# One layer of a four-layer graph network: x and the bias are added on TensorE, ScalarE copies the result, VectorE keeps the statistics

## The chip, the cores and the metric

The kernel runs on 1 core of one Trainium2 chip. The metric is the device time of one execution in microseconds; the median of three runs is shown. Engines that matter are TensorE (PE, with its weight load PEld), VectorE (DVE), ScalarE (ACT), GpSimd (POOL, which issues gathers) and SyncE (SP, which issues loads and stores). They run side by side and meet only at semaphores.

## The reference

50000 nodes with 128 features each, 50000 edges sorted by destination, four layers. Each layer computes h = max(layernorm(x), 0), something from h and the edges, and adds it to x. The layer that is changed is the second:

```python
msg = x[src] * edge_weight[:, None]
agg = jax.ops.segment_sum(msg, dst, num_segments=num_nodes)
deg = jnp.maximum(jax.ops.segment_sum(jnp.ones_like(edge_weight), dst, num_segments=num_nodes), 1.0)
agg = agg / deg[:, None]
return x + alpha * (agg @ W.T + b)
```

There x is the normed h; the kernel carries r1, the residual x plus this layer's own h, so that the layer has to form x2 = r1 + alpha * b + agg @ (alpha * W.T) and from x2 the next normed h2 = max(layernorm(x2), 0). All of it is float32.

## The kernel before

The program is a sequence of phases: setup, route, enter, then the layers attend, weigh, norm, close and relate. Each phase has its own program for each engine and ends with a barrier of all engines. Only weigh is changed, and two instructions are added to the route phase.

Weigh goes over the nodes in 98 groups of 512 (4 tiles of 128), from the last nodes to the first. For every group the rows of h1 at the sources of its edges have to be summed. GpSimd gathers them, 128 edges a time, into a ring of 64 tiles (`weigh_ring`, L1395). The list of (edge tile, node tile) pairs is cut into 98 slices of eight pairs. For each slice VectorE makes eight 128x128 matrices with the edges' weights at their destinations (`weigh_pick`, L1422, after a copy of two columns of numbers, L1414), and TensorE multiplies them with the ring's tiles into one of four PSUM banks (`weigh_sums`, L1448). How many slices must be done before a group is complete is in a table; both engines read it and run a while loop, so that a lap has no slice, one, or several towards the end.

The order of the work is that of the code. Each engine runs one lap per group, eight laps to a turn of a hardware loop, and `t.at(lag)` in a lap is the work on the group that many laps back. In lap t:

- TensorE merges the slices, clears the bank of group t+3 (L1453) and so reports the sums of group t; transposes the scaled sums of t-1 (L1702, `weigh_paT`); and multiplies the transposed sums of t-2 with W1T, which is alpha * W.T (L2034, four 128x128 products into the bank `weigh_pv`, of which there are two). The last product reports `lin_done`.
- ScalarE scales the sums of t by 1/deg (L1738, `weigh_ag`), copies the transposed sums of t-1 out of PSUM (L2007, `weigh_agT`), and makes h2 of t-7 with the scales (L2014).
- VectorE makes the picks of the lap's slices, then for t-3 adds the bias to x (L1983), adds the product to it into `weigh_xo` (L1986), and takes the row statistics of it (L1709, L1712). Every fourth lap it works out the scales of four groups (L1719 to L1732, 13 small instructions).
- SyncE loads x of t (L1662) and stores xo and h of t-8 (L1671).

VectorE must not overwrite half a slice's picks before TensorE has used them, so it can be at most one slice ahead. In the listing, `done(eng, sem, g)` waits until the semaphore has counted group g, `ahead(eng, sem, g, k)` until it has counted group g-k, `landed` waits for a load and `drained` for a store.

Of the kernel before, what the change touches and what calls it, by code (L numbers as in the profile page):

```python
# [23 lines left out]
P = 128  # L24
D = 128
Q = 4
# [1097 lines left out]
def route_phase(nc, c, s):  # L1124
# [3 lines left out]
    with Phase(nc, "route") as ph:  # L1128
# [82 lines left out]
        def _(dve):  # L1211
            dve.memset(c["blank"][:, :], 0.0)
            dve.memset(c["one"][:, :], 1.0)
            dve.tensor_scalar(c["minus"][:, :], c["ident"][:, :], -1.0, None, ALU.mult)
# [709 lines left out]
def weigh_layer(nc, a, c, s):  # L1924


    with Phase(nc, "weigh") as ph:
# [22 lines left out]
        @block.sync  # L1950
        def _(sp):
            sp.wait_ge(blanked, 1)

            def body(t):
                if g := t.at(0):
                    ahead(sp, r_done, g, 4)
                    loaded.load(sp, x, s["r1"], g)
                if g := t.at(8):
                    done(sp, x_done, g)
                    done(sp, h_done, g)  # L1960
                    xo_stored.store(sp, s["x2"], xo, g)
                    h_stored.store(sp, s["h2"], h, g)
            laps(sp, body, DEPTH, 4)
            xo_stored.end(sp)
            h_stored.end(sp)
# [6 lines left out]
        def _(dve):  # L1972
# [3 lines left out]
            def body(t):  # L1976
                if g := t.at(0):
                    until(g)
                if g := t.at(3):
                    k, u = g.slot(8), g.slot(4)  # L1980
                    loaded.landed(dve, g)
                    xo_stored.drained(dve, g)
                    dve.tensor_tensor(x[:, u], x[:, u], over_q(c["ab"], P), ALU.add)  # L1983
                    dve.drain()
                    done(dve, lin_done, g)
                    dve.tensor_tensor(xo[:, k], q4(pv[g.slot(2)][:, :]), x[:, u], ALU.add).then_inc(r_done, 1)  # L1986
                    dve.drain()
                    row_statistics(dve, xo, k, sums, mv).then_inc(x_done, 1)
# [9 lines left out]
        def _(act):  # L1998
            def body(t):
# [4 lines left out]
                if g := t.at(1):  # L2004
                    done(act, agt_done, g)
                    ahead(act, lin_done, g, 2)
                    act.activation(agT[:, g.slot(2)], paT[g.slot(2)][:, :], ACT.Copy).then_inc(agT_done, 1)  # L2007
                if g := t.at(7):
# [11 lines left out]
        def _(te):  # L2020
            until = m.tensor_start(te)

            def body(t):
# [6 lines left out]
                if g := t.at(2):  # L2030
                    done(te, agT_done, g)
                    ahead(te, r_done, g, 2)
                    for q in range(Q):
                        last = te.matmul(pv[g.slot(2)][:, q * P:(q + 1) * P], agT[:, g.slot(2), q * P:(q + 1) * P],  # L2034
                                         c["W1T"][:, :], start=True, stop=True)
# [284 lines left out]
def build(nc, a, out):  # L2320
# [8 lines left out]
    with Phase(nc, "const") as ph:  # L2329
# [18 lines left out]
        c["one"] = ph.sb("one", [P, 1], BF16)  # L2348
        c["qidx"] = ph.sb("qidx", [P, ET], I32)
# [42 lines left out]
```

## Time and profile before

| | |
|---|---|
| median of 3 runs | 6071.48 us (6066.56 to 6072.24) |
| the profiled execution, whole | 6057.82 us |
| its span | 6056.1 us |
| busy: PE, DVE, ACT, POOL | 4411, 3464, 2394, 3488 us |
| weigh, from its first instruction to the last scales | 2348 to 3157 us |
| mean granted TensorE clock | 0.824 of full |

The profile is of one execution, and all rows are from it. Times in rows count from the start of its span. "Idle before" is the time an engine did nothing ahead of an instruction, with what ended it; "issue" there means that the trace shows nothing that it waited for. A f32 product of TensorE shows as two records, so x8 in a row are four products. The granted clock is given as a share of full speed, 1.0 for 2.4 GHz and 0.5 for 1.2 GHz.

### The profile page before, as it was taken

The page shows a single profiled execution, that of the slowest core. Times are in us where ns is not written, and L with a number is a line of the kernel's source. Part 1 is how long each engine was busy: PE and PEld are TensorE (multiplying, and loading weights), DVE is VectorE, ACT ScalarE, POOL GpSimd, SP SyncE. Part 2 cuts the span into 40 slices and gives each one's busy share as a digit, 9 for nine tenths or more (in the row PEclk, how much of TensorE's full clock was granted, in tenths as well). Part 3 has the DMA queues.
Part 4 walks back from the last instruction along what each step waited for, and adds up shares of the span by engine and source line. Part 5 has one row for each costly group of instructions (what it writes and reads, how often), then busy time and mean ns, then how long its engine had stood idle before and what let it go on. Part 6 is the DMA issues. An engine that isn't in the chain of part 4 may idle for free. (4 is left out here: it accounts for less than half of the span.)

```text
span 6056.1 us, 109515 instructions
## 1 busy us (share of the span) xinstructions
PE 4411.4 (73%) x20702; PEld 3139.7 (52%) x20703; DVE 3463.6 (57%) x11447; ACT 2393.6 (40%) x5908; POOL 3488.0 (58%) x3294
## 2 busy tenths in 40 slices
PE   1998467666677754566659999997555669888887
PEld 1888344444444443555546777775444535444444
DVE  4998155555555546666652333333666558777776
ACT  1999134444444434434333333332111124333343
POOL 2776684444567873433555222453646667777776
PEclk9999677777767656778779999998666679999898
DMA  4998444444444534544444444442655434444445
GB/s 84 323 329 289 101 97 113 111 104 100 110 112 116 117 77 119 143 123 132 126 124 137 123 127 123 133 125 77 143 112 130 103 79 129 119 118 117 115 110 104
DMA packets 949427, 783.23 MB, mean 129 GB/s; under 512 B 86768, under 2 KB 805645, under 8 KB 948974
## 3 DMA queue, kind: packets, MB, share of 16 engines
q1 hardware_dynamic: 795038, 568.31, 31.9%
q0 software_dynamic: 139104, 197.12, 15.0%
q10 hardware_dynamic: 14832, 13.51, 1.2%
q14 instruction: 382, 3.13, 0.2%
q8 instruction: 71, 1.16, 0.1%
HBM read 430.30 MB, written 359.82 MB: 130 GB/s over the span
## 5 line engine op out<-in xcount | busy, mean ns | idle before, releaser
L875 PE MATMUL relate_pm<-relate_mk,const_Wrel 128*128 128x512 f32 x1616 | 768.5, 632 | 33.9 <-DVE relate_mk L781 33.9
L1395 POOL DMA_INDIRECT norm_ring<-t_h,const_gidx x391 | 392.1, 1003 | 630.7 <-PE norm_sums L1448 461.2
L1517 POOL DMA_INDIRECT attend_ring<-t_node,const_gidx x392 | 399.4, 1019 | 510.6 <-PE attend_sums L1636 367.5
L1533 POOL DMA_INDIRECT attend_ring<-t_nodeq,const_qidx x392 | 623.9, 1592 | 119.5 <-issue 117.9
L1395 POOL DMA_INDIRECT weigh_ring<-t_h,const_gidx x391 | 379.2, 970 | 481.4 <-PE weigh_sums L1448 271.5
L738 POOL DMA_INDIRECT relate_got<-t_state,relate_gi x416 | 489.3, 1176 | 152.8 <-issue 124.6
L1395 POOL DMA_INDIRECT close_ring<-t_mix,const_gidx x391 | 392.4, 1003 | 304.8 <-PE close_sums L1448 118.1
L781 DVE SCALAR_TENSOR_TENSOR relate_mk<-relate_marks,relate_ehT 128x512 f32<-128x512 uint8 x808 | 501.9, 689 | 81.2 <-ACT relate_ehT L838 68.1
L875 PEld LDWEIGHTS relate_pm<-relate_mk,const_Wrel 128*128 128x128 f32 x1616 | 321.0, 204 | 413.0 <-issue 307.0
L1636 PE MATMUL attend_sums<-attend_ring,attend_pick 128*128 x1568 | 514.8, 491 | 0.1
L750 POOL DMA_INDIRECT t_sums<-relate_row,relate_si x392 | 436.9, 1115 | 126.5 <-issue 118.6
L1448 PE MATMUL close_sums<-close_ring,close_pick 128*128 x1568 | 322.0, 389 | 257.5 <-DVE close_pick L1426 171.3
L1448 PE MATMUL weigh_sums<-weigh_ring,weigh_pick 128*128 x1568 | 288.3, 357 | 302.9 <-DVE weigh_pick L1422 252.6
L1634 PE MATMUL attend_degrees<-const_one,attend_pick 128*128 128x1 bf16 x784 | 162.7, 207 | 451.3 <-issue 268.7
L1448 PEld LDWEIGHTS close_sums<-close_ring,close_pick 128*128 128x128 f32 x1568 | 297.6, 292 | 294.3 <-issue 294.3
L1636 PEld LDWEIGHTS attend_sums<-attend_ring,attend_pick 128*128 128x128 f32 x1568 | 424.4, 331 | 48.0
L1448 PEld LDWEIGHTS weigh_sums<-weigh_ring,weigh_pick 128*128 128x128 f32 x1568 | 264.0, 261 | 323.8 <-issue 322.2
L830 ACT ACTIVATE relate_act<-relate_got 128x128 f32<-128x128 f32 x412 | 169.7, 482 | 626.4 <-DMA relate_got<-t_state,relate_gi 621.4
L1634 PEld LDWEIGHTS attend_degrees<-const_one,attend_pick 128*128 128x128 bf16 x784 | 113.7, 145 | 475.5 <-issue 475.5
L2101 DVE COPY norm_agT<-norm_pT 128x512 f32<-128x512 f32 x98 | 67.8, 692 | 511.2 <-PE norm_pT L1702 511.0
L2165 PE MATMUL norm_po<-const_W,norm_fT 128*128 128x256 f32 x1568 | 354.5, 379 | 1.4 <-ACT norm_fT L2132 1.4
L2165 PEld LDWEIGHTS norm_po<-const_W,norm_fT 128*128 128x128 f32 x1568 | 297.8, 190 | 84.0 <-issue 46.4
(294 smaller groups left out, 10127.4 us busy)
## 6 DMA issues: line engine op xcount, KB each, us to landing
t_node<-enter_hp SPq DMA_DIRECT2D x97, 512.0 KB
t_state<-close_xo SPq DMA_DIRECT2D x97, 260.0 KB
relate_x<-t_state SPq DMA_DIRECT2D x97, 260.0 KB
t_sums<-const_zeros SPq DMA_DIRECT2D x97, 258.0 KB
relate_ag<-t_sums SPq DMA_DIRECT2D x97, 258.0 KB
enter_x<-in_x_dram SPq DMA_DIRECT2D x97, 256.0 KB
t_xb<-enter_xb SPq DMA_DIRECT2D x97, 256.0 KB, 3.3
t_nodeq<-enter_hq SPq DMA_DIRECT2D x97, 256.0 KB
```

The source lines that it names most:

```text
L738: pl.indirect_dma_start(out=self.got[:, g.slot, q], out_offset=None, in_=self.s[self.table][:, :], in_offset=bass.IndirectOffsetOnAxis(ap= ...
L750: pl.indirect_dma_start(out=self.s["sums"][:, :], out_offset=bass.IndirectOffsetOnAxis(ap=self.si[:, g.slot, q:q + 1], axis=0), in_=self.r ...
L781: dve.scalar_tensor_tensor(self.mk[:, r % self.MK], self.marks[:, g.slot, 1, :], float(r), self.hT[:, g.half], ALU.is_equal, ALU.mult).the ...
L830: last = act.activation(self.act[:, g.half, q], self.got[:, g.slot, q, 0:D], ACT.Relu, bias=self.got[:, g.slot, q, D + 1:D + 2], scale=sel ...
L875: te.matmul(self.pm[g.half % len(self.pm)][:, :], self.c["Wrel"][:, r, :], self.mk[:, r % self.MK], start=r == 0, stop=r == self.R - 1).th ...
L1395: pl.indirect_dma_start(out=self.ring[:, (t % RING) * D:(t % RING + 1) * D], out_offset=None, in_=self.table[:, :], in_offset=bass.Indirec ...
L1448: last = te.matmul(self.sums[:, bass.ds(outs[k], P)], self.pick[:, k], self.ring[:, bass.ds(offsets[k], D)], start=False, stop=False, skip ...
L1517: pl.indirect_dma_start(out=self.ring[:, (t % RING) * 2 * D:(t % RING + 1) * 2 * D], out_offset=None, in_=self.table[:, :], in_offset=bass ...
L1533: pl.indirect_dma_start(out=self.ring[:, (t % RING) * 2 * D + D:(t % RING + 1) * 2 * D], out_offset=None, in_=self.side_table[:, :], in_of ...
L1634: te.matmul(self.degrees[:, bass.ds(tiles_of[k], 1)], self.pick[:, k].bitcast(BF16)[:, 1::2], self.c["one"][:, :], start=False, stop=False ...
L1636: last = te.matmul(self.sums[:, bass.ds(outs[k], P)], self.pick[:, k], self.ring[:, bass.ds(offsets[k] * 2, D)], start=False, stop=False, ...
L2165: last = te.matmul(po[:, q * 2 * D:(q + 1) * 2 * D], fT[:, g.slot(2), k, q * P:(q + 1) * P], c["W2"][:, k, :], start=k == 0, stop=k == 1)
```

## The change

In weigh, VectorE no longer adds. TensorE forms the whole of x2 in the bank `weigh_pv`: it starts the bank with the product of the identity matrix and x (512 columns), accumulates the product of a row of ones with the bias, which stands four times in a row of 512, and then accumulates the four products with W1T. ScalarE copies the bank to `weigh_xo`, in its lap between the copy of the transposed sums and h2, and this copy reports `r_done`. VectorE waits for it and takes the statistics. TensorE, and no longer VectorE, waits for the load of x, and the next load into that slot waits for `lin_done`. ScalarE, and no longer VectorE, waits until the slot of xo is drained.

```diff
--- before.py
+++ after.py
@@ -1211,6 +1211,8 @@
         def _(dve):
             dve.memset(c["blank"][:, :], 0.0)
             dve.memset(c["one"][:, :], 1.0)
+            dve.memset(c["ones"][:, :], 1.0)
+            dve.tensor_copy(c["abs4"][:, :, :], over_q(c["ab"], 1))
             dve.tensor_scalar(c["minus"][:, :], c["ident"][:, :], -1.0, None, ALU.mult)
             dve.tensor_copy(c["qidx"][:, :].rearrange("p (g q) -> p g q", q=Q), c["lists"][:, 1, EMORE - EG:EMORE, :])
             dve.tensor_copy(c["gidx"][:, :].rearrange("p (g q) -> p g q", q=Q), c["lists"][:, 0, EMORE - EG:EMORE, :])
@@ -1953,7 +1955,7 @@
 
             def body(t):
                 if g := t.at(0):
-                    ahead(sp, r_done, g, 4)
+                    ahead(sp, lin_done, g, 4)
                     loaded.load(sp, x, s["r1"], g)
                 if g := t.at(8):
                     done(sp, x_done, g)
@@ -1977,14 +1979,9 @@
                 if g := t.at(0):
                     until(g)
                 if g := t.at(3):
-                    k, u = g.slot(8), g.slot(4)
-                    loaded.landed(dve, g)
-                    xo_stored.drained(dve, g)
-                    dve.tensor_tensor(x[:, u], x[:, u], over_q(c["ab"], P), ALU.add)
+                    k = g.slot(8)
                     dve.drain()
-                    done(dve, lin_done, g)
-                    dve.tensor_tensor(xo[:, k], q4(pv[g.slot(2)][:, :]), x[:, u], ALU.add).then_inc(r_done, 1)
-                    dve.drain()
+                    done(dve, r_done, g)
                     row_statistics(dve, xo, k, sums, mv).then_inc(x_done, 1)
                 if groups := t.four(2, 3):
                     dve.drain()
@@ -2005,6 +2002,10 @@
                     done(act, agt_done, g)
                     ahead(act, lin_done, g, 2)
                     act.activation(agT[:, g.slot(2)], paT[g.slot(2)][:, :], ACT.Copy).then_inc(agT_done, 1)
+                if g := t.at(2):
+                    done(act, lin_done, g)
+                    xo_stored.drained(act, g)
+                    act.activation(xo[:, g.slot(8)], q4(pv[g.slot(2)][:, :]), ACT.Copy).then_inc(r_done, 1)
                 if g := t.at(7):
                     k, turn = g.slot(8), g.slot(8) // 4
                     act.wait_ge(nb_done, g.turn(4) + 1)
@@ -2028,11 +2029,16 @@
                     ahead(te, agT_done, g, 2)
                     turned(te, paT[g.slot(2)], ag, g.slot(2), c).then_inc(agt_done, 1)
                 if g := t.at(2):
+                    loaded.landed(te, g)
+                    ahead(te, r_done, g, 2)
+                    te.matmul(pv[g.slot(2)][:, :], c["ident"][:, :], x[:, g.slot(4)].rearrange("p q w -> p (q w)"),
+                              start=True, stop=False, skip_group_check=True)
+                    te.matmul(pv[g.slot(2)][:, :], c["ones"][:, :], c["abs4"][:, :, :].rearrange("p q w -> p (q w)"),
+                              start=False, stop=False, skip_group_check=True)
                     done(te, agT_done, g)
-                    ahead(te, r_done, g, 2)
                     for q in range(Q):
                         last = te.matmul(pv[g.slot(2)][:, q * P:(q + 1) * P], agT[:, g.slot(2), q * P:(q + 1) * P],
-                                         c["W1T"][:, :], start=True, stop=True)
+                                         c["W1T"][:, :], start=False, stop=q == Q - 1, skip_group_check=True)
                     last.then_inc(lin_done, 1)
             laps(te, body, DEPTH, 4)
 
@@ -2346,6 +2352,8 @@
         c["need"] = ph.sb("need", [1, 4, NB], I32)
         c["minus"] = ph.sb("minus", [P, P])
         c["one"] = ph.sb("one", [P, 1], BF16)
+        c["abs4"] = ph.sb("abs4", [1, Q, D])
+        c["ones"] = ph.sb("ones", [1, P])
         c["qidx"] = ph.sb("qidx", [P, ET], I32)
         c["quads"] = ph.sb("quads", [1, QUAD_LEAD + SLICES], I32)
         c["iota"] = ph.sb("iota", [P, P])
```

On TensorE, here is the end of an ordinary lap inside the loop before the change, after the slice's products. `weigh_sums<-const_blank` is the clear of a bank, `weigh_paT` the transposes.

```order
L1448 MATMUL weigh_sums<-weigh_ring,weigh_pick 128x128
L1465 REGISTER_ALU
L1463 UNCONDITIONAL_BRANCH
L1453 MATMUL weigh_sums<-const_blank 128x512
L1702 MATMUL weigh_paT<-const_ident,weigh_ag 128x128 x4
L2034 MATMUL weigh_pv<-const_W1T,weigh_agT 128x128 x4
```

And the same place now, where `weigh_x` is the group's x and `const_abs` is the row with the bias:

```order
L1467 REGISTER_ALU
L1465 UNCONDITIONAL_BRANCH
L1455 MATMUL weigh_sums<-const_blank 128x512
L1704 MATMUL weigh_paT<-const_ident,weigh_ag 128x128 x4
L2034 MATMUL weigh_pv<-weigh_x,const_ident 128x512
L2036 MATMUL weigh_pv<-const_abs,const_ones 128x512
L2040 MATMUL weigh_pv<-const_W1T,weigh_agT 128x128 x4
```

The two products of 512 columns stand between the transposes and the products with W1T, on which `lin_done` hangs.

On VectorE, the lap before the change, from the copy of the columns to the reading of the next lap's count of slices:

```order
L1414 COPY weigh_near<-const_near 128x16
L1418 REGISTER_ALU
L1422 TENSOR_SCALAR weigh_pick<-const_iota,weigh_near 128x128 x8
L1465 REGISTER_ALU
L1463 UNCONDITIONAL_BRANCH
L1983 TENSOR_TENSOR weigh_x<-weigh_x,const_ab 128x512
L1986 TENSOR_TENSOR weigh_xo<-weigh_pv,weigh_x 128x512
L1709 BN_STATS weigh_bn<-weigh_xo 128x6 x4
L1712 BN_AGGR weigh_mv<-weigh_bn 128x2 x4
L1462 TENSOR_LOAD const_pace
L1462 ISA x2
```

And now:

```order
L1416 COPY weigh_near<-const_near 128x16
L1420 REGISTER_ALU
L1424 TENSOR_SCALAR weigh_pick<-const_iota,weigh_near 128x128 x8
L1467 REGISTER_ALU
L1465 UNCONDITIONAL_BRANCH
L1711 BN_STATS weigh_bn<-weigh_xo 128x6 x4
L1714 BN_AGGR weigh_mv<-weigh_bn 128x2 x4
L1464 TENSOR_LOAD const_pace
L1464 ISA x2
```

Both adds are gone, and the statistics (BN_STATS) follow the picks directly; their wait is now for ScalarE. On ScalarE, a lap before and now:

```order
L2014 ACTIVATE weigh_h<-weigh_xo,weigh_nb,weigh_rs 128x128 x4
L1738 ACTIVATE weigh_ag<-weigh_sums,const_rdt 128x128 x4
L2007 ACTIVATE weigh_agT<-weigh_paT 128x512
L2014 ACTIVATE weigh_h<-weigh_xo,weigh_nb,weigh_rs 128x128 x4
L1738 ACTIVATE weigh_ag<-weigh_sums,const_rdt 128x128 x4
```

```order
L2015 ACTIVATE weigh_h<-weigh_xo,weigh_nb,weigh_rs 128x128 x4
L1740 ACTIVATE weigh_ag<-weigh_sums,const_rdt 128x128 x4
L2004 ACTIVATE weigh_agT<-weigh_paT 128x512
L2008 ACTIVATE weigh_xo<-weigh_pv 128x512
L2015 ACTIVATE weigh_h<-weigh_xo,weigh_nb,weigh_rs 128x128 x4
L1740 ACTIVATE weigh_ag<-weigh_sums,const_rdt 128x128 x4
```

The copy of `weigh_pv` stands ahead of the four instructions of h2.

## Rows read from the trace of the kernel before

**Rows 1.** Windows view, middle and end of weigh; busy us per engine, clock, DMA.
```profile
2385.00:3041.00 656.00, 398.94 (x2321) 343.80 (x2321) 442.94 (x1805) 263.47 (x757) 297.80 (x308) 0.79 0.47 132
3041.00:3157.00 116.00, 63.68 (x396) 55.79 (x396) 76.20 (x309) 36.68 (x101) 53.80 (x55) 0.82 0.40 114
```

**Rows 2.** Grouped lines of weigh: busy us, mean ns, then idle before by releaser.
```profile
L1448 PE MATMUL weigh_sums<-weigh_ring,weigh_pick 128*128 x1568 | 288.3, 357 | 302.9 <-DVE weigh_pick L1422 252.6 <-POOLq L1400 39.1 <-issue 8.7
...
L1422 DVE TENSOR_SCALAR weigh_pick<-const_iota,weigh_near 128x128 f32<-128x128 f32 x784 | 213.2, 357 | 38.2 <-PE weigh_sums L1448 21.7 <-issue 13.0
...
L1738 ACT ACTIVATE weigh_ag<-weigh_sums,const_rdt 128x128 f32<-128x128 f32 x392 | 112.2, 371 | 500.8 <-PE weigh_sums L1453 500.8
...
L1986 DVE TENSOR_TENSOR weigh_xo<-weigh_pv,weigh_x 128x512 f32<-128x512 f32 x98 | 67.8, 692 | 15.2 <-PE weigh_pv L2034 6.5 <-issue 2.8
...
L2007 ACT ACTIVATE weigh_agT<-weigh_paT 128x512 f32<-128x512 f32 x98 | 60.4, 617 | 0.0
```

**Rows 3.** Order of time, VectorE, one lap; start us, busy us, line, idle before.
```profile
2515.44 0.17 DVE L1414 COPY weigh_near<-const_near 128x16 f32 x1 [5.45 <-issue]
2515.77 2.14 DVE L1422 TENSOR_SCALAR weigh_pick<-const_iota,weigh_near 128x128 f32<-128x128 f32 x8 [0.16 <-issue]
2517.83 0.69 DVE L1983 TENSOR_TENSOR weigh_x<-weigh_x,const_ab 128x512 f32<-128x512 f32 x1
2518.66 0.69 DVE L1986 TENSOR_TENSOR weigh_xo<-weigh_pv,weigh_x 128x512 f32<-128x512 f32 x1 [0.15 <-issue]
2519.45 0.87 DVE L1709 BATCH_NORM_STATS2 weigh_bn<-weigh_xo 128x6 f32<-128x128 f32 x4
2520.39 0.38 DVE L1712 BATCH_NORM_AGGREGATE weigh_mv<-weigh_bn 128x2 f32<-128x6 f32 x4
2521.93 0.18 DVE L1414 COPY weigh_near<-const_near 128x16 f32 x1 [1.16 <-issue]
```

**Rows 4.** Order of time, VectorE, scales and the loop's end.
```profile
2561.98 0.18 DVE L1719 TENSOR_SCALAR weigh_ve<-weigh_mv 128x16 f32<-128x16 f32 x1 [0.17 <-issue]
...
2566.56 0.69 DVE L1983 TENSOR_TENSOR weigh_x<-weigh_x,const_ab 128x512 f32<-128x512 f32 x1 [1.40 <-issue]
...
2575.39 0.18 DVE L1414 COPY weigh_near<-const_near 128x16 f32 x1 [5.96 <-issue]
```

**Rows 5.** Order of time, TensorE, the same turn of the loop.
```profile
2517.03 3.78 PE L1448 MATMUL weigh_sums<-weigh_ring,weigh_pick 128*128 x16 [5.18 <-DVE weigh_pick L1422]
...
2523.53 2.17 PE L1448 MATMUL weigh_sums<-weigh_ring,weigh_pick 128*128 x16 [0.69 <-DVE weigh_pick L1422]
2525.66 0.39 PE L1453 MATMUL weigh_sums<-const_blank 1*128 1x512 bf16 x1
...
2527.46 0.39 PE L1453 MATMUL weigh_sums<-const_blank 1*128 1x512 bf16 x1
...
2576.99 3.77 PE L1448 MATMUL weigh_sums<-weigh_ring,weigh_pick 128*128 x16 [12.94 <-DVE weigh_pick L1422]
...
2583.50 2.17 PE L1448 MATMUL weigh_sums<-weigh_ring,weigh_pick 128*128 x16
```

**Rows 6.** Order of time, TensorE, the norm layer at full clock.
```profile
3654.81 1.02 PE L2145 MATMUL norm_pf<-norm_hT,const_W1r 128*128 128x512 f32 x2
3655.67 1.95 PE L1448 MATMUL norm_sums<-norm_ring,norm_pick 128*128 x16
```

**Rows 7.** Order of time, TensorE, the attend layer.
```profile
1512.26 1.91 PE L1900 MATMUL attend_sums<-attend_h,const_minus 128*128 128x512 f32 x2
```

**Rows 8.** Order of time, TensorE, last slices of weigh.
```profile
3118.19 3.48 PE L1448 MATMUL weigh_sums<-weigh_ring,weigh_pick 128*128 x16 [3.01 <-issue]
3122.52 2.05 PE L1448 MATMUL weigh_sums<-weigh_ring,weigh_pick 128*128 x16 [0.85 <-issue]
```

**Rows 9.** Order of time, GpSimd, the last gather of weigh.
```profile
3110.73 0.94 POOL L1395 DMA_INDIRECT weigh_ring<-t_h,const_gidx  x1 [0.30 <-issue]
```

## The prediction

> **What bounds the kernel now.** Only the layer called weigh and two small instructions of the setup are touched, so I read the stage first: the split of the span into stretches, then the grouped lines with their idle time, then single laps of VectorE and TensorE in order of time. The stage lasts from 2348 to 3157 us, 809 of 6056 us [rows 1]. No engine is busy throughout in its long middle: VectorE 443 of 656 us, TensorE 399, GpSimd 298, ScalarE 263 [rows 1]. The idle time tells more. Of TensorE's 303 us of idle time ahead of the merge products (L1448), 253 end with VectorE's pick matrices, and VectorE's picks themselves waited only 22 us for TensorE; the add of the product (L1986) waited 6.5 us [rows 2]. So TensorE waits for VectorE and VectorE for almost nobody.
>
> One lap of VectorE [rows 3]: copy of the slice's two columns at 2515.44, eight picks from 2515.77, x + bias at 2517.83, product + x at 2518.66, statistics 2519.45 to 2520.77, then 1.16 us in which the engine waits for nothing that the trace shows (register loads and the branches of the loop that counts slices), and the next copy at 2521.93: 6.49 us. Every fourth lap the scales follow (2561.98 until the next x add at 2566.56, so 4.75 us from the end of the statistics in place of 1.16), and once in eight laps the loop goes back, with an idle stretch of 5.96 us [rows 4]. A full-clock lap of TensorE is 3.93 us (2523.53 to 2527.46), and a lap without a slice about 1.8 us (2525.66 to 2527.46, clear, transposes and product) [rows 5]. After long idle time its clock is at the lower of its levels, half speed: the same 16 records that took 2.17 us at 2523.53 take 3.77 us at 2576.99, and the whole lap 6.51 us (to 2583.50) [rows 5].
>
> **The change part by part.**
> VectorE loses both 128x512 adds: 2517.83 to 2519.45 is 1.62 us, less the drain that stays, so 1.53 us (the mean of 1.62 here and of laps where the second add follows without the 0.15 us). Its slice lap becomes 6.49 - 1.53 = 4.96 us. Were that all, the 84 laps of the middle (656 us, 7.81 each, 84 of the 98 adds [rows 1, 2]) would give 84 x 1.53 = 128 us. This is the upper end of the gain.
>
> TensorE gains two products of 512 columns in f32 per lap. Such a product holds the engine 0.86 us at full clock (3654.81 to 3655.67) [rows 6], and is busy 1.91 us at half clock (1512.26) [rows 7]. The one-row f32 product is nowhere in the trace: the nearest rows are the one-row bf16 clear with 0.39 us (2525.66) [rows 5] as the lower end and the full f32 product as the upper; I take 0.86, as width and type are those of that row and only the depth differs. The sum is 1.72 us per lap at full clock (1.25 with the lower end). TensorE's slice lap becomes 5.65 us, its empty lap 3.55, and the slow lap after a long idle time 8.05: its excess lies between those of two rows (6.51 - 3.93 = 2.6 at most, and 2517.03 to 2523.53 less its 0.69 of idle time and 3.93 = 1.9 at least, of which I take 2.4, as more work now falls into the slow stretch).
> The Trainium skill (FP8 and Floating Point Precision, TensorE Precision Notes) says that true FP32 takes four passes through the array. By that 4 x 512 columns at 2.4 GHz are 0.85 us, whatever the depth; the trace has no one-row f32 product to show it.
>
> ScalarE gains one copy of 128x512 from PSUM, 0.62 us as in L2007 [rows 2]. It waits most of the stage (501 us ahead of L1738 [rows 2]), so the time itself is covered; what counts is its place. It reads the product that TensorE finishes last in its lap, so the statistics can start 0.7 us (0.62 and the hand-over) after the end of TensorE's previous lap. Behind it on ScalarE stand the relus of h, for which SyncE's stores wait, and the next lap's scaled sums (L1738), which come a merge later; all of ScalarE's work is 263 us in 84 laps [rows 1], 3.1 us a lap, and with the copy 3.8 of about 7.1.
>
> The added wait is the point. 4.96 us of VectorE stand against 5.65 of TensorE: in laps with a slice TensorE becomes the longer one, and VectorE waits in lap t for group t-3, whose product ends TensorE's lap t-1. I followed one turn of the loop (eight laps, 2515.44 to 2575.39, 59.95 us; slices in laps 0, 1, 3, 4, 5, 6, scales in 2 and 6). With times from its start, picks half ready 1.4 us and all ready 2.4 us after the lap's start, statistics 1.35: TensorE lap 0 runs 1.4 to 9.45 (slow, as it had idled), lap 1 to 15.1, lap 2 (empty) to 18.6. VectorE starts lap 1 at 4.9, but may take the statistics only at 10.15, and starts lap 2 at 12.65; there it waits for 15.8, does statistics and scales, and starts lap 3 at 21.9. TensorE has idled 4.7 us and lap 3 is slow again: 23.3 to 31.35, then 37.0, 42.65, 48.3. VectorE waits for 32.05, 37.7 and 43.35, starts lap 4 at 26.8, 5 at 34.55, 6 at 40.2, 7 at 49.45, and with the 5.96 us of the loop's end is done at 56.75: 3.2 us gained. The next two turns by the same rules (to 2637.80 with its empty lap in 3, to 2697.66 with empty laps 1 and 7) give 53.0 in place of 62.4 and 55.95 in place of 59.9, so 9.4 and 3.9. The mean is 5.5 us per turn; 84 laps are 10.5 turns, together 58 us.
>
> The start (2348 to 2385) waits for gathers (39 us of TensorE's idle time end with GpSimd's queue, there and at the end [rows 2]) and stays. In the last stretch (3041 to 3157) there are several slices to a lap: TensorE's own period from slice to slice is 4.33 us (3118.19 to 3122.52) [rows 8], VectorE's saving and TensorE's added 1.7 us stand against each other; I take 0. Gathering ends at 3110.73 [rows 9], 20 us before the last slice, so GpSimd is no new bound; a gather takes it 0.94 + 0.30 = 1.24 us [rows 9], so the 308 of the middle [rows 1] need 382 of what will be 598 us.
>
> SyncE's loads of x are now released by TensorE's product, a lap earlier than by VectorE's add, and x is used a lap earlier; the load is issued about four laps ahead either way, cost 0. The slot of xo must be drained a lap earlier; its store is issued two laps (over 11 us) before, cost 0. The setup adds a memset and a 1x512 copy: at most 0.8 us by the 0.69 of a 512-wide row [rows 3].
>
> The sum: 6057.8 (the profiled execution, 1.7 above its span) - 58 + 1 = 6001. The median of the runs is 13.7 above that execution, so I give 6071.5 - 57 = 6014.
>
> **The rivals.**
> A. TensorE never becomes late (short idle times keep its clock up, slow laps are rare): 128 us, 5944. For it: with idle times of 0.69 us and even less the products ran at 2.17 us [rows 5]. Against: 5.65 exceeds 4.96 even at full clock. Half way lies about 5975.
> B. Nothing is gained: the saved 1.53 us per lap turns wholly into waiting for ScalarE's copy. By the working above this needs every slow lap at 9.5 us instead of 8.05 and three of them in a turn (3 x 1.45 = 4.4, and the first extra slow lap 2.4, together more than 5.5). Then 6071.
> C. Slower. The added products lie in the slow stretch and do not end it: a lap wholly at half clock is 3.77 for the merge, twice 1.76 for what follows it in the 3.93, and 3.7 for the two new products (1.91 each, less what overlaps), 10.9 us. Against 5.65 or 8.05, three such laps in a turn cost 32.7 - 21.75 = 11 us and outweigh the 5.5: +5.5 x 10.5 = 58 us, 6129. It decides from two such laps per turn upward (21.8 - 16.1 = 5.7, break-even). Against it: in rows 5 the slow stretch ends within 6.5 us of the resumption although the engine was busy throughout. For it: in the attend layer at 1512.26 half clock is the state of a whole lap [rows 7], and the stage's mean granted clock is only 0.79 [rows 1].
> The Trainium skill has a rule that speaks for C (TensorE: Matmul & The Clock Gate, A second HAM failure mode: psum-queue depth-cycling): short idle times between groups of matmuls that go round the PSUM banks can make the clock swing, and throughput falls. By that rule the time would be C's. The trace agrees in part: the clock does swing in this stage (2.17 and 3.77 us for the same records), but after idle times of 3 us and more and not after 0.69.
>
> **How the numbers follow.** Forecast (gain of 20 to 95 us) 0.60; A (over 95) 0.08; B 0.17; C 0.12; the remaining 0.03 is that precision or a placement changes something I don't see, either way. A measurement of this kernel can tell from no change about 0.2%, 12 us. B is spread over -20 to +12, mostly within. So faster 0.76, same 0.12, slower 0.12. The likeliest case's own range is 5975 to 6050; the range with the bounds reaches to half way between forecast and A and past B: 5962 to 6078.
>
> **What would show it.** L1983 and L1986 gone from VectorE (98 times 1.38 us, 135 us busy); two new TensorE lines, one product each per group, starting 0.86 us apart at full clock; if the one-row product shows 0.3 the lap is shorter and the gain larger. VectorE's idle time ahead of the statistics should be new, about 1 to 3 us in the laps behind a slow TensorE lap, and end with ScalarE's copy; TensorE's idle time for picks should fall from 253 to under 130 us. The stage should last about 752 us. The forecast is wrong if the statistics never wait (A), or if the records of the merge products stay at 3.7 us in most laps and the granted clock falls below 0.75 (C).

## The result, and the profile after

The changed kernel takes 6050.8 us, the median of 10 runs (6044.0 to 6058.1), against 6068.2 us for the kernel before in 10 runs beside it (6052.1 to 6074.0). The ratio is 0.9974 with a 95% interval of 0.9964 to 0.9985. That is 17 us gained, where 57 were forecast: a gain, but less than a third of the forecast one. The profiled execution took 6044.4 us with a span of 6042.7.

The span cut at the first instruction of each layer shows where the time went (us; weigh runs from its first bank clear to that of norm, close from its first bank clear to relate's first merge product, relate to the end of the span):

| layer | before | after | gained |
|---|---|---|---|
| setup and route | 117.9 | 118.3 | -0.4 |
| enter | 512.1 | 512.4 | -0.3 |
| attend | 1718.5 | 1725.2 | -6.7 |
| weigh | 810.9 | 775.5 | 35.4 |
| norm | 1046.5 | 1047.7 | -1.2 |
| close | 666.3 | 688.2 | -21.9 |
| relate | 1183.9 | 1175.4 | 8.5 |

So two things happened. Weigh gained 35 us rather than 58, and close, in which no line was changed, lost 22.

First weigh. The windows of the kernel after, cut as in [rows 1] (window, its length, busy us and instructions of TensorE, its weight loads, VectorE, ScalarE and GpSimd, then granted clock, DMA share, GB/s):

```profile
2385.00:3015.00 630.00, 542.46 (x2724) 357.42 (x2723) 342.87 (x1684) 318.90 (x852) 302.43 (x319) 0.92 0.51 139
3015.00:3135.00 120.00, 80.12 (x422) 57.27 (x421) 59.77 (x267) 42.51 (x111) 50.73 (x54) 0.84 0.39 110
```

In the long middle VectorE fell from 443 to 343 us and TensorE rose from 399 to 542, now 86% of the stretch. Its mean granted clock rose from 0.79 to 0.92. In the last stretch VectorE's share fell from 66% to 50% and TensorE's rose from 55% to 67%. The grouped lines of the stage after (line, engine, operation, count, busy us and mean ns, then idle time before and what ended it), which answer to [rows 2]:

```profile
L1450 PE MATMUL weigh_sums<-weigh_ring,weigh_pick 128*128 x1568 | 244.6, 319 | 117.5 <-DVE weigh_pick L1424 65.0 <-issue 26.0 <-POOLq L1402 24.8
...
L2036 PE MATMUL weigh_pv<-const_abs,const_ones 1*128 1x512 f32 x196 | 110.7, 645 | 0.0
L2034 PE MATMUL weigh_pv<-weigh_x,const_ident 128*128 128x512 f32 x196 | 104.1, 614 | 0.0
...
L1711 DVE BATCH_NORM_STATS2 weigh_bn<-weigh_xo 128x6 f32<-128x128 f32 x392 | 85.5, 281 | 131.0 <-ACT weigh_xo L2008 126.5 <-issue 1.5
```

TensorE's wait for picks fell from 253 to 65 us. VectorE's statistics, which did not wait before, now wait 126.5 us for ScalarE's copy. The roles are exchanged, as forecast. The sizes are read from single laps, TensorE in order of time (start, busy us, then the instruction and its idle time):

```profile
2579.83 3.61 PE L1450 MATMUL weigh_sums<-weigh_ring,weigh_pick 128*128 x16 [3.86 <-DVE weigh_pick L1424]
...
2587.46 2.05 PE L1450 MATMUL weigh_sums<-weigh_ring,weigh_pick 128*128 x16
...
2590.24 1.02 PE L2034 MATMUL weigh_pv<-weigh_x,const_ident 128*128 128x512 f32 x2
2591.20 1.12 PE L2036 MATMUL weigh_pv<-const_abs,const_ones 1*128 1x512 f32 x2
2592.25 1.16 PE L2040 MATMUL weigh_pv<-const_W1T,weigh_agT 128*128 128x128 f32 x8
2594.47 1.71 PE L1450 MATMUL weigh_sums<-weigh_ring,weigh_pick 128*128 x13 [1.07 <-issue]
```

The x product holds the engine 2590.24 to 2591.20 = 0.96 us, the one-row bias product 1.05 us. The full-clock slice lap is 2587.46 to 2593.41 = 5.95 us without the 1.07 us of idle time behind it, against 5.65 forecast. The slow lap is 2579.83 to 2587.46 = 7.63 us, against 8.05. VectorE over the same laps:

```profile
2583.68 2.14 DVE L1424 TENSOR_SCALAR weigh_pick<-const_iota,weigh_near 128x128 f32<-128x128 f32 x8
2588.11 0.87 DVE L1711 BATCH_NORM_STATS2 weigh_bn<-weigh_xo 128x6 f32<-128x128 f32 x4 [2.29 <-ACT weigh_xo L2008]
...
2594.07 0.87 DVE L1711 BATCH_NORM_STATS2 weigh_bn<-weigh_xo 128x6 f32<-128x128 f32 x4 [0.99 <-ACT weigh_xo L2008]
```

The first lap's picks are done at 2585.82, and the statistics could follow; they wait 2.29 us more. In the second lap the last product on TensorE ends at 2593.41 and the statistics start at 2594.07: the copy and its hand-over cost 0.66 us (0.7 forecast).

Then close. Its lines are the same in both kernels, and so is the work. The group of picks on VectorE and of merges on TensorE, first of the kernel before:

```profile
L1448 PE MATMUL close_sums<-close_ring,close_pick 128*128 x1568 | 322.0, 389 | 257.5 <-DVE close_pick L1426 171.3 <-POOLq L1400 64.9 <-issue 19.7
...
L1426 DVE TENSOR_TENSOR close_pick<-const_iota,const_near 128x512 f32<-128x512 f32 x196 | 129.9, 691 | 169.7 <-PE close_sums L1448 101.4 <-issue 68.1
```

and of the kernel after:

```profile
L1450 PE MATMUL close_sums<-close_ring,close_pick 128*128 x1568 | 321.8, 388 | 280.7 <-DVE close_pick L1428 203.2 <-POOLq L1402 71.2 <-issue 5.7
...
L1428 DVE TENSOR_TENSOR close_pick<-const_iota,const_near 128x512 f32<-128x512 f32 x196 | 129.6, 690 | 197.9 <-PE close_sums L1450 107.9 <-issue 89.9
```

Busy times agree within 0.3 us. VectorE's picks have 22 us more idle time that ends with nothing the trace shows ("issue"), and TensorE waits 32 us more for the picks. In order of time this is nine stalls (stretches in which VectorE stands idle), one in each turn of VectorE's loop, some 50 us apart. Two of them:

```profile
4373.03 1.29 DVE L1428 TENSOR_TENSOR close_pick<-const_iota,const_near 128x512 f32<-128x512 f32 x2 [4.25 <-issue]
...
4423.76 1.29 DVE L1428 TENSOR_TENSOR close_pick<-const_iota,const_near 128x512 f32<-128x512 f32 x2 [4.26 <-issue]
```

The kernel before has none above 3.5 us in close but for one at the very end (3.79 at 4846.03). The DMA view of close (4178 to 4866 us) has one queue that differs, named instruction: packets and MB, first before, then after:

```profile
q14 instruction: 17, 0.14, 0.1%
```
```profile
q14 instruction: 64, 0.52, 0.3%
```

Each packet is 8.2 KB. In close the kernel after has 47 packets more in this queue, about five a turn.

### The profile page after: what moved, and what is told of

Its sections match the earlier page's. It is cut to its first block and busy times, and to the rows that moved or that the text cites. A ratio compares the mean times of both kernels' runs of the same rounds, so it can differ in the third digit from the quotient of the medians.

```text
span 6042.7 us, 110105 instructions
## 1 busy us (share of the span) xinstructions
PE 4551.3 (75%) x21094; PEld 3144.9 (52%) x21095; DVE 3337.7 (55%) x11253; ACT 2456.7 (41%) x6006; POOL 3477.5 (58%) x3294
## 5 line engine op out<-in xcount | busy, mean ns | idle before, releaser
L738 POOL DMA_INDIRECT relate_got<-t_state,relate_gi x416 | 473.5, 1138 | 152.8 <-issue 125.3
L781 DVE SCALAR_TENSOR_TENSOR relate_mk<-relate_marks,relate_ehT 128x512 f32<-128x512 uint8 x808 | 500.2, 687 | 56.1 <-ACT relate_ehT L838 40.5
L2138 ACT ACTIVATE norm_fT<-norm_pf,const_bns 128x512 f32<-128x512 f32 x196 | 152.4, 778 | 475.8 <-PE norm_pf L2151 473.5
L1740 ACT ACTIVATE close_ag<-close_sums,const_rdt 128x128 f32<-128x128 f32 x392 | 112.0, 368 | 554.3 <-PE close_sums L1455 554.3
```

Of the source, the lines that this page charges most:

```text
L738: pl.indirect_dma_start(out=self.got[:, g.slot, q], out_offset=None, in_=self.s[self.table][:, :], in_offset=bass.IndirectOffsetOnAxis(ap= ...
L781: dve.scalar_tensor_tensor(self.mk[:, r % self.MK], self.marks[:, g.slot, 1, :], float(r), self.hT[:, g.half], ALU.is_equal, ALU.mult).the ...
```

## The experiments

**The place of VectorE's code.** The change takes instructions off VectorE's program ahead of close: counted in the compiled programs, close's loop (299 instructions) starts at instruction 6655 before and 6557 after. Of blocks of 128 instructions that is place 127 and place 29. The theory: where a loop starts decides whether its code must be fetched again in each turn; no trace shows the fetch as such, only the packets and the stalls. The rival: close lost time through something that the change does in the layers before, or by chance. Drains that do nothing else, put ahead of norm's loop, move only the code; 98 of them set close's loop of the kernel after back to place 127, 30 of them set that of the kernel *before* to place 29.

```
             until = m.vector_start(dve)          # norm's vector program
+            for _ in range(98):                  # 30 in the kernel before
+                dve.drain()
```

98 drains in the kernel after:

> The changed kernel with 98 drains added to VectorE's program early in the norm layer, so that all that follows on VectorE stands at the place, counted in instructions, where it stood before the change. Theory P (place of the code): the close layer lost 22 us because its loop on VectorE stands elsewhere and the loop's end now waits for instructions; close is back at 663 to 668 us between the starts of its first clear and of the relate layer, VectorE's idle stretches of over 4 us there are gone, and the whole time is 20 us below the changed kernel's, ratio to before about 0.994. Rival D (data places in SBUF, moved by the two new constants) or rival E (chance of one execution): under D close stays at 688 us and the ratio at 0.997 to 0.998; under E close lies anywhere between 663 and 688.

Measured: 6029.3 us (6022.4 to 6034.6), ratio 0.9948 (0.9934 to 0.9962); close 667.8 us. 98 more instructions made the kernel 21 us faster between the medians, which come from different sets of runs; by the ratios to the kernel before it is 16 us, and between the profiled spans 19. No stall above 3.5 us is left in close's loop; the queue's row:

```profile
q14 instruction: 19, 0.16, 0.1%
```

30 drains in the kernel before:

> The kernel before with 30 drains added at the same place, which moves the rest of VectorE's program by 30 instructions; 30 is 128 less 98. Theory P with blocks of 128 instructions: close becomes 20 to 25 us slower, with nine idle stretches of over 4 us on VectorE, ratio 1.003. Theory P without that block size: close anywhere. Rivals D and E: close as before at 666 us, ratio 1.000 to 1.001.

Measured: 6082.9 us (6073.0 to 6089.2), ratio 1.0033 (1.0021 to 1.0046); close 694.3 us, weigh unchanged at 812.3. The stalls and the packets appear in a kernel in which weigh's arithmetic is untouched; in order of time on VectorE, one of the nine at the turns of the loop:

```profile
4401.61 1.29 DVE L1426 TENSOR_TENSOR close_pick<-const_iota,const_near 128x512 f32<-128x512 f32 x2 [4.34 <-issue]
```

and the queue in the DMA view of the same stretch:

```profile
q14 instruction: 61, 0.50, 0.2%
```

Both directions hold, so the loss in close is the place of VectorE's code, not the change's arithmetic. Is it the block of 128 or just one lucky address? Two kernels at other places, timed once each (48 drains: place 77; 109 drains: place 10):

> The changed kernel with 48 drains: the close loop starts at place 77 of its 128. So far places 127 and 110 were fast, 29 and 53 slow. If the loop of 299 instructions is held whole as long as it touches three blocks of 128, one side of a boundary is fast and the other slow, and 299 touches three blocks for 85 of 128 places: 77 should be fast, close 667 us. If only places near 127 are good, close is 688 us or more.

Measured: 6021.4 us, close 666.1, no stall.

> The changed kernel with 109 drains: the close loop starts at place 10 of its 128. By the three blocks the fast stretch of 85 places holds 110 and 127 and neither 29 nor 53; with 77 inside, it ends between 127 and 28, and 10 is undecided. I expect fast, close 667 us; a slow one, 688, would put the end of the stretch between 127 and 10.

Measured: 6020.1 us, close 662.7, no stall. Both fast. Over all kernels run here close took 661 to 669 us at places 4, 10, 77, 86, 110 and 127, and 688 to 706 at 29 and 53. So it is not one lucky address, and the bad places seen lie together, somewhere between 10 and 77. The rule behind this (which places are bad, and why) is not settled; that the place decides is. The packets alone do not tell the time either: in the kernel with close at place 53 (below) the relate layer has 24 of them, where the eleven others have 123 to 125, and is no faster for it (1195.7 us).

**How much the f32 bias product costs.** Theory: TensorE's lap sets the stage, so a cheaper bias product shortens it. The bias is split once, in the setup, into three bf16 parts (ab3) in rows 0 to 2 of a 128x512 bf16 tile, the other rows zero, and one bf16 product against ones adds it (shown are the two tiles that change; the splitting in the setup is left out). The edit changes type and depth together, from one f32 row to 128 bf16 rows:

```
-        c["abs4"] = ph.sb("abs4", [1, Q, D])
-        c["ones"] = ph.sb("ones", [1, P])
+        c["abs4"] = ph.sb("abs4", [P, Q, D], BF16)   # rows 0..2: the bias in three bf16 parts
+        c["ones"] = ph.sb("ones", [P, P], BF16)
```

> The changed kernel with the bias product in bf16: three rows of a 128-row operand hold the three bf16 parts of the bias, one pass in place of four. Theory L (TensorE's lap is the bound of weigh): the lap falls by the 1.05 us that the one-row f32 product holds the engine less 0.3 for the bf16 one, 0.75 us; weigh falls by 40 to 60 us from 775. Rival H (VectorE's lap with its wait for ScalarE's copy is the bound, the product's length does not matter): weigh falls by less than 15 us. The close layer is not predicted here.

Measured: 6032.3 us, ratio 0.9952 (0.9935 to 0.9969); weigh 743.7 us, 32 less than after. That lies between the two theories, under the 40 to 60 of L and over the 15 of H: the product matters, but of the 0.93 us that the pair of products becomes shorter (2.01 to 1.08 us, shown at the end) 98 laps would give 91 us, and about a third comes out. Close stood at place 53 and took 706.0 us, so the total hides most of it. With 79 more drains ahead of norm (close at place 4):

> The bf16 bias kernel with 79 drains early in the norm layer, which puts VectorE's loop of the close layer 5 instructions behind where the kernel before has it, counted modulo 128. Theory P: close falls from 706 to about 667 us and the whole by 35 us to about 5997, ratio 0.989. Rival: close stays over 690, since the data places of that kernel are the cause.

Measured: 5985.1 us (5979.4 to 5988.8), ratio 0.9877 (0.986 to 0.9893); weigh 742.7, close 661.1. This beats both kernels: the kernel before by 77 us beside it, the kernel after by 66 us between the medians, which come from different sets of runs, or 59 by the ratios.

**Where VectorE keeps one add.** Now VectorE adds x to the product in its bank, the bias comes by TensorE, and neither the x product nor ScalarE's copy is there. VectorE's part, against the kernel after:

```
-                    done(dve, r_done, g)
+                    loaded.landed(dve, g)
+                    xo_stored.drained(dve, g)
+                    done(dve, lin_done, g)
+                    dve.tensor_tensor(xo[:, k], q4(pv[g.slot(2)][:, :]), x[:, u], ALU.add).then_inc(r_done, 1)
+                    dve.drain()
                     row_statistics(dve, xo, k, sums, mv).then_inc(x_done, 1)
```

With the bf16 bias product:

> VectorE adds x to the bank as before the change, TensorE adds the bias alone with a bf16 product in one pass, ScalarE has no copy. Theory L: VectorE's lap is 6.49 - 0.8 = 5.7 us, TensorE's 3.9 + 0.3, VectorE is the bound again and no wait is added, so weigh is 811 - 0.8 x 84 = 744 us, 30 below the changed kernel. Rival H gives the same. Rival N (TensorE's clock falls back as it idles more): weigh at 760 or more.

Measured: 6006.7 us, ratio 0.9913 (0.9896 to 0.9930); weigh 762.2, close 664.1 (place 110). The 744 of L and H was missed, and the time lies where rival N had it (760 or more). N's sign is there too: the granted clock over weigh is 0.82, against 0.90 in the kernel after, and a merge record takes 343 ns, against 319. The bias product costs almost nothing here (TensorE in order of time, 0.21 us from start to start):

```profile
2604.62 0.38 PE L2048 MATMUL weigh_pv<-const_abs,const_ones 128*128 128x512 bf16 x1
2604.83 1.05 PE L2052 MATMUL weigh_pv<-const_W1T,weigh_agT 128*128 128x128 f32 x8
```

but TensorE again waits 203 us of the stage for picks: VectorE, with its 0.79 us add back, is the longer engine. With the one-row f32 bias product as in the kernel after:

> VectorE adds x, TensorE adds the bias alone by the one-row f32 product, no copy on ScalarE. Theory L: TensorE's lap is 3.93 + 1.05 = 5.0 us, under VectorE's 5.7, so the product in f32 costs almost nothing against the bf16 one here: weigh 762 to 772 us. Rival: each slow lap of TensorE is felt, weigh 775 to 785. Its close loop starts at place 86: fast by the three blocks.

Measured once: 6027.9 us; weigh 788.4, above what either theory gave. The waits of VectorE in 2400 to 3000 us (total us, times, longest), first f32, then bf16:

```profile
DVE weigh_xo L1986 <- PE weigh_pv L2036: 54.2, 27, 5.6
```
```profile
DVE weigh_xo L2002 <- PE weigh_pv L2052: 21.3, 11, 4.0
```

So the f32 product puts 33 us of waiting back on VectorE. Adding both on TensorE with a cheap bias product (743) is better than either mixed form (762, 788), and the one-row f32 product is the dear part. How much of the 19 us between 762 and 743 is the moved x is not shown. VectorE's stall at the end of each turn of weigh, of the kind seen in close, is 6.3 to 7.3 us in the mixed bf16 form and 4.0 to 5.4 in the kernel with 79 drains: over the eight turns 54 against 36 us, 18 of the 26 us by which these turns differ. VectorE's loop of weigh also stands at another place there (125 for 98) and has another length, and no kernel here separates this from the add.

**Is the bf16 kernels' gain itself a matter of place?** The longer setup had also moved VectorE's loops of attend (place 127 to 23) and weigh (74 to 98), and attend had become 13 to 18 us shorter than in the kernel after. Two kernels part this. The first has the arithmetic of the kernel after at the bf16 kernel's places (24 drains ahead of attend's loop, 74 ahead of norm's):

> The kernel after, with 24 drains ahead of VectorE's program of the attend layer and 74 ahead of that of the norm layer. The arithmetic is that of the kernel after; VectorE's loops of attend, weigh and close start at places 23, 98 and 127 of 128, as they do in the bf16-bias kernel (23, 98) and in the kernel before (127). Theory P (the place of the loop sets attend's time and the start of weigh's, and the product's precision the rest): attend falls from about 1722 us to 1708 to 1712, the head of weigh from 166 to 155 to 161, the eight loop turns stay at 467, close at 661 to 668; in all about 0.991 to 0.992. Rival Q (the place does nothing in attend; what made it faster there came from the bias product's precision or the longer setup): attend 1720 to 1726, head 166, total as the kernel with 98 drains, 0.995. Rival R (the 28 us that the bf16 bias took off weigh were also its place): the eight turns fall to 444 to 449.

Measured: 6028.0 us, ratio 0.993 (0.9912 to 0.9948); attend 1710.2, weigh 783.7 (head 171.1, eight turns 468.3), close 663.8. The second has the bf16 product at the places of the kernel with 98 drains:

> The kernel after with the bias as one bf16 product, with 104 drains ahead of VectorE's attend program and 98 ahead of the norm layer's: its loops of attend, weigh and close start at places 127, 74 and 127, exactly those of the kernel after with 98 drains, so the two differ in the bias product (and its setup) alone. Theory P: attend back at 1718 to 1726, head of weigh 164 to 167, the eight turns 444 to 450, close 661 to 668; in all about 0.990 to 0.991. Rival Q: attend stays at 1708 to 1712, total as the bf16 kernel with 79 drains, 0.988. Rival R: the eight turns go back to 467 and weigh to 776.

Measured: 5992.0 us, ratio 0.9876 (0.9859 to 0.9892); attend 1724.6, weigh 741.4 (head 157.7, eight turns 446.2), close 668.7.

Attend follows the place: 1707.7 to 1712.0 us in the four kernels at 23, 1718.5 to 1726.0 in the eight at 125 and 127, of which the second of these is one. VectorE's waits ahead of attend_z in attend (600 to 2340 us), of the kernel with 98 drains, then of the first of these two:

```profile
DVE attend_z L1558 <- issue: 197.2, 82, 9.9
```
```profile
DVE attend_z L1558 <- issue: 172.1, 75, 5.5
```

25 us fewer of unexplained waiting, the longest 5.5 instead of 9.9. Over all kernels this wait is 172 to 176 us at place 23 and 178 to 197 at 125 and 127, the longest 5.5 to 5.7 and 8.6 to 10.0. But the whole gained nothing that can be told: the spans are 6023.5 and 6023.1, as weigh, norm and relate came out 4, 4 and 5 us longer. The third theory fell: the turns of weigh follow the product (446 against 468), not the place. The first theory missed too, on weigh's head: it is the bias product that shortens it (157.7 against 166.2 at the same places), not the place.

## Why the prediction was wrong

Of the 57 us forecast, 17 were measured. By the layers of the profiled executions weigh fell short by 23 us (35 for 58) and close, priced at nothing, lost 22; attend and relate moved by -7 and +8.5.

**Right: what changes places.** VectorE gave up its 135 us of adds, statistics wait for ScalarE's copy (59 times in the stage, 2.1 us each on average, 1 to 3 forecast), TensorE's wait for picks is 65 us (under 130 forecast), the hand-over is 0.66 us (0.7). SyncE's earlier loads and the slot of xo cost nothing that shows.

**Near, in part by luck: the gain of a turn.** Cut by the stall at the loop's end, the three turns that were walked through lasted 59.95, 62.4 and 59.9 us before and 56.1, 54.9 and 55.7 after. That is 3.9, 7.5 and 4.2 us, against 3.2, 9.4 and 3.9. All eight turns between the first and the last such stall went from 506.8 to 467.6 us, 4.9 each; 5.5 was forecast. But the forecast kept the stall at the loop's end as it was, and the stall itself became shorter, which nothing in the working foresaw. It was 5.96 us at the end of the first walked turn [rows 4]; at the ends of the next two, in VectorE's order of time:

```profile
2637.80 0.17 DVE L1414 COPY weigh_near<-const_near 128x16 f32 x1 [5.35 <-issue]
...
2697.66 0.17 DVE L1414 COPY weigh_near<-const_near 128x16 f32 x1 [5.93 <-issue]
```

and after the change at the ends of all three:

```profile
2578.23 0.17 DVE L1416 COPY weigh_near<-const_near 128x16 f32 x1 [4.17 <-issue]
...
2633.15 0.17 DVE L1416 COPY weigh_near<-const_near 128x16 f32 x1 [4.70 <-issue]
...
2688.80 0.17 DVE L1416 COPY weigh_near<-const_near 128x16 f32 x1 [4.18 <-issue]
```

Over the eight turns the stalls sum to 44.1 us before and 36.5 after. Without them a turn gained 2.1, 6.8 and 2.5 us in the three walked and 4.0 on average. So the laps gave less than forecast, 7.6 of the 39 us are the stall, and why it became shorter is open.

**Mis-sized within it: TensorE's two products.** 0.86 + 0.86 us were taken from [rows 6]. They are 0.96 + 1.05, so 2.01 us for 1.72, and the slice lap is 5.95 us for 5.65. The one-row product was the operation that the trace of before did not show, and it lies above both bounds given (0.39 and 0.86). The upper bound rested on width and type alone, with the depth taken to cost nothing. The weight loads show what else the one-row product changes (TensorE's weight load in order of time, kernel after, then the bf16 kernel with 104 drains):

```profile
2591.20 0.29 PEld L2036 LDWEIGHTS weigh_pv<-const_abs,const_ones 1*128 1x128 f32 x2 [0.76 <-issue]
2592.25 0.97 PEld L2040 LDWEIGHTS weigh_pv<-const_W1T,weigh_agT 128*128 128x128 f32 x8 [0.76 <-ACT weigh_agT L2004]
```
```profile
2588.09 0.10 PEld L2054 LDWEIGHTS weigh_pv<-const_abs,const_ones 128*128 128x128 bf16 x1 [0.24 <-issue]
2588.52 1.08 PEld L2058 LDWEIGHTS weigh_pv<-const_W1T,weigh_agT 128*128 128x128 f32 x8 [0.33 <-issue]
```

The load for the one-row product starts together with its product (both at 2591.20), and so does the first load for the products behind it (2592.25). In the bf16 kernel the load starts 0.43 us ahead of its product (2588.09 for 2588.52), under the x product, and the next one 0.2 us ahead (2588.52 for 2588.74). It is so in all 98 groups of both kernels. How much of the 1.05 us that explains is not shown apart. The slow lap, 7.63 us for 8.05, went the other way. By the Trainium skill (FP8 and Floating Point Precision, TensorE Precision Notes) four passes come to an estimated 0.85 us; the lap after shows 1.05, and the measurement decides.

**Wrong: the gain of a turn was spread over the stage.** The prediction multiplied by 10.5 turns. Only 8 are turns of that kind, and they gave 39 us for 44. The head, from the stage's start to the first stall, went from 166.9 to 166.3 us, and the tail, behind the last, from 137.2 to 141.6 (0 was forecast). That is 39.2 + 0.6 - 4.4 = 35.4 us for 58: the other 2.5 turns were to bring 14 and lost 4. In the head (2348.5 to 2515.4 us) TensorE waited for picks and gathers 35.6 + 21.8 us before,

```profile
L1448 PE MATMUL weigh_sums<-weigh_ring,weigh_pick 128*128 x304 | 59.2, 372 | 57.8 <-DVE weigh_pick L1422 35.6 <-POOLq L1400 21.8 <-issue 0.3
```

and in its own head (2356.0 to 2522.2) still 15.1 + 9.0 after,

```profile
L1450 PE MATMUL weigh_sums<-weigh_ring,weigh_pick 128*128 x304 | 49.6, 328 | 25.0 <-DVE weigh_pick L1424 15.1 <-POOLq L1402 9.0 <-issue 0.8
...
L2036 PE MATMUL weigh_pv<-const_abs,const_ones 1*128 1x512 f32 x44 | 24.7, 640 | 0.0
L2034 PE MATMUL weigh_pv<-weigh_x,const_ident 128*128 128x512 f32 x44 | 23.0, 604 | 0.0
```

For 33 us less of idle time, 48 us of new products stand in it. The head falls from 166.2 us in the kernel with 98 drains to 157.7 with the bf16 product at the same places, so TensorE's products hold it now, at least in part; the prediction had this argument for the tail and did not use it for the laps between 2385 and 2515.

**Wrong: "Only the layer called weigh and two small instructions of the setup are touched".** This first sentence, which put every other layer at nothing without a reason, cost as much as the errors on weigh together. 98 fewer instructions on VectorE moved the start of close's loop from place 127 to 29, and close lost 22 us. The two experiments with drains show it from both sides (+28 us in close when put in, -20 when taken out). The case of "a placement changes something I don't see" had a chance of 0.03 and no price.

**The rest of the difference.** Attend lost 7 and relate gained 8.5. In the six other kernels with attend at places 125 and 127 it takes 1721 to 1726 us, so the 1718.5 of the kernel before is the odd one; relate takes 1179 to 1196 in the ten others, so the 1175.4 of the kernel after is. Each is one profiled execution, and no cause is claimed for either.

**The rivals.** A did not happen: the statistics wait. B did not either in weigh, since each turn gained 2.6 us at least. C is ruled out by the profile: the granted clock in the middle rose to 0.92, and the merge records shortened from 357 to 319 ns. The rule of the Trainium skill on swings of the clock (TensorE: Matmul & The Clock Gate, A second HAM failure mode: psum-queue depth-cycling) does not decide here: the busier TensorE had the higher clock, 0.92 against 0.79. It still swings behind long idle times (3.61 us behind 3.86 us of idle time, for the records that take 2.05). The prediction tied the slow records to idle times of 3 us and more; in the kernel before, the 16 records at 2712.43 take 3.64 us behind 2.59 us of idle time.

**Open.** Which places are bad and by what mechanism. Why weigh's own loop has a stall of 4.0 to 7.3 us in every turn at each of its places (74, 98, 101, 117 and 125); its code may be fetched again in every turn everywhere, as the instruction queue has 65 or 66 packets in weigh in every kernel, but no kernel here has weigh without them. How much of weigh's 35 us is that its loop became shorter and moved from place 117 to 74: no kernel has the arithmetic of before at another place. Between 74 and 98 with the same arithmetic the eight turns take 467.5 and 468.3 us. What an f32 product with 128 rows for the bias would cost. Why VectorE's add with the f32 bias product comes to 788 us and not 762 to 772; and it was timed once, where the arithmetic of the kernel after gave 775 to 784 in five kernels. Why attend's 12 us are not found in the total.

## What to carry to other kernels

When an edit removes or adds instructions on an engine whose later loops are hundreds of instructions long, every loop behind it is part of the change: compare all stages, look for equal stalls of 4 us once per turn that end with nothing shown, and for packets in the instruction queue, and try a few drains ahead of the loop before judging the edit. When work goes from a saturated engine to an idle one, price each new product by a row of its own kind and depth between such neighbours, or by a high upper bound, and multiply a gain per turn only by the turns that were like the one walked through. Where one row or a constant must be added on TensorE, a bf16 product of its parts in a wide tile is worth trying against the f32 one.

## What the hardware showed that was not expected

- The same loop of 299 instructions on VectorE takes 661 to 669 us or 688 to 706 us with its start at another place in blocks of 128 instructions; in the slow cases each turn has a stall of 4.2 to 4.5 us (place 29) or 5.6 to 6.4 us (place 53), and the instruction queue moves some 45 packets of 8.2 KB more in the stage.
- A one-row f32 product of 512 columns holds TensorE 1.05 us, longer than the full f32 product of the same width (0.86 us in [rows 6]). The x product ahead of it takes 0.96 us from start to start; with a bf16 product behind it, it takes 0.86, and that bf16 product of 128 rows 0.22. In order of time, of the bf16 kernel with 104 drains:

```profile
2587.66 1.02 PE L2052 MATMUL weigh_pv<-weigh_x,const_ident 128*128 128x512 f32 x2
2588.52 0.38 PE L2054 MATMUL weigh_pv<-const_abs,const_ones 128*128 128x512 bf16 x1
2588.74 1.05 PE L2058 MATMUL weigh_pv<-const_W1T,weigh_agT 128*128 128x128 f32 x8
```

The pair costs 2.01 us in the kernel after and 1.08 here.

- The weight load of the one-row f32 product, and the first one behind it, start within 2 ns of their products in all 98 groups, so they run under no other product; with 128 bf16 rows the same two start some 0.4 and 0.2 us ahead.
